# Cross-attention with a routed FFN: context taken two steps ahead, and quantised rows turned by DMA transposes

**Profile.** How to read it: one execution, slowest core, us unless ns; L and a number is a source line. 1 busy time by engine, 2 the same in 40 slices (tenths; PEclk the granted TensorE clock), 3 DMA queues, 4 the chain that set the end, 5 groups by cost and what they waited for, 6 DMA issues and landing times.

```text
span 2296.2 us, 48199 instructions
## 1 busy us (share of the span) xinstructions
PE 2226.0 (97%) x16408; PEld 1888.1 (82%) x16408; DVE 1353.6 (59%) x2901; ACT 1126.0 (49%) x2684; POOL 742.1 (32%) x837
## 2 busy tenths in 40 slices
PE   6899999999999999999989999999998999999999
PEld 4788888888888888888867899999997888888887
DVE  4456666666666666665657476667666643443433
ACT  2566676666667666666664255555553110110100
POOL 1134434444444344444424133223322411211110
PEclk9899999999999999999979999999999999999999
DMA  4011211211212112112144577677767532322121
GB/s 128 23 58 46 63 51 50 67 47 53 61 44 62 51 50 67 48 53 63 38 122 122 167 246 244 224 236 249 242 222 240 167 105 73 92 73 92 55 73 37
DMA packets 167642, 241.35 MB, mean 105 GB/s; under 512 B 52416, under 2 KB 98496, under 8 KB 167584
## 3 DMA queue, kind: packets, MB, share of 16 engines
q1 hardware_dynamic: 149408, 194.36, 26.4%
q0 software_dynamic: 18176, 46.21, 6.9%
HBM read 193.11 MB, written 47.41 MB: 105 GB/s over the span
## 4 chain that ended last, share of the span: by engine, by line
PE 94%; DVE 2%; DMA 2%; ACT 1%; SPq 1%; issue 1%; POOL 0%; ACTq 0%; DVEq 0%; POOLq 0%
PE prep_ps L55 37%; PE s_ps L55 21%; PE pt_ps L1084 8%; PE pt_ps L55 8%; PE s_ps L1075 4%; PE tail_ps L1095 4%; PE tail_ps L55 2%; PE prep_ps L1034 2%; PE prep_ps L1059 1%; PE tail_ps L1122 1%; PE tail_ps L1112 1%; PE tail_ps L1101 1%; PE prep_ps L1064 1%; ACT xnT L975 1%; PE tail_ps L1350 1%
## 5 line engine op out<-in xcount | busy, mean ns | idle before, releaser
L55 PE MATMUL prep_ps<-wkvT,ctxT 128*125 128x512 f32 x1152 | 300.7, 411 | 4.2 <-DVE ctxT L668 3.8
L713 DVE TENSOR_REDUCE neg_max<-s_ps 112x2 f32<-112x750 f32 x256 | 237.7, 930 | 104.5 <-PE s_ps L1075 104.5
L55 PE MATMUL prep_ps<-ctxT,wkvT 128*128 128x376 f32 x1536 | 294.8, 341 | 1.3 <-DVE kT L698 1.3
L960 ACT ACTIVATE pT<-pt_ps 125x448 f32<-125x448 f32 x384 | 210.3, 548 | 163.2 <-PE pt_ps L1084 140.5
L953 ACT ACTIVATE probs<-s_ps,neg_max 112x375 f32<-112x375 f32 x512 | 289.3, 583 | 0.8 <-DVE neg_max L713 0.8
L55 PEld LDWEIGHTS prep_ps<-ctxT,wkvT 128*128 128x128 f32 x1536 | 258.7, 188 | 1.9 <-DVE kT L698 1.6
L55 PEld LDWEIGHTS prep_ps<-wkvT,ctxT 128*125 128x125 f32 x1152 | 212.2, 191 | 56.4 <-DVE ctxT L668 3.1
L1084 PEld LDWEIGHTS pt_ps<-ident,probs 112*125 112x125 f32 x1536 | 217.1, 192 | 43.3 <-issue 13.8
L1591 POOL DMA_INDIRECT picked<-expert_rows,rows x112 | 111.0, 991 | 433.6 <-DVE total L1703 360.1
L1084 PE MATMUL pt_ps<-ident,probs 112*125 112x112 f32 x1536 | 241.6, 280 | 4.8 <-ACT pT L960 4.6
L1335 POOL DMA_INDIRECT xg<-xn_rows,slots x64 | 126.9, 1983 | 304.1 <-DMA slots<-slot_tokens 274.0
(11 more groups left out here) (239 smaller groups left out, 4549.6 us busy)
## 6 DMA issues: line engine op xcount, KB each, us to landing
ctx_in<-in_ctx_dram SPq DMA_DIRECT2D x32, 750.0 KB
gate_in<-in_L_ffn_w_gate_dram SPq DMA_DIRECT2D x32, 704.0 KB, 4.7
up_in<-in_L_ffn_w_up_dram SPq DMA_DIRECT2D x32, 704.0 KB, 6.2
down_in<-in_L_ffn_w_down_dram SPq DMA_DIRECT2D x32, 512.0 KB, 7.1
expert_rows<-y SPq DMA_DIRECT2D x32, 512.0 KB, 2.7
x_in<-in_x_dram SPq DMA_DIRECT2D x32, 224.0 KB, 2.6
x_res<-in_x_dram SPq DMA_DIRECT2D x32, 224.0 KB, 2.7
base_rows<-base SPq DMA_DIRECT2D x32, 224.0 KB
```

What stands on the lines that cost most here:

```text
L55: done = nc.tensor.matmul(out, left[i], right[j], start=first and n == 0, stop=last and n == 2)
L713: dve.tensor_reduce(neg_max[:, 2 * p:2 * p + 2], s_ps[0:N, two, 0:M], axis=AX.X, op=ALU.max, negate=True).then_inc(max_ready, 1)
L960: act.activation(pT[u // KM % 2][:, u % KM, :], pt_ps[0:KP, 0:HG * N], ACT.Copy).then_inc(pt_done, 1)
```

**Starting point.**

| stretch, us | TensorE busy | VectorE | ScalarE | GpSimd | granted clock |
|---|---|---|---|---|---|
| 0 to 60 (weights, batch 0) | 38.5 | 26.9 | 15.5 | 6.3 | 0.93 |
| 500 to 1000 (steps) | 493.0 | 326.0 | 344.4 | 217.4 | 1.00 |
| 1100 to 1200 (steps end) | 88.8 | 60.7 | 66.9 | 35.4 | 0.85 |
| 1300 to 1800 (experts) | 492.8 | 340.4 | 255.2 | 146.0 | 0.99 |
| whole span, 2296.2 | 2226.0 (97%) | 1353.6 | 1126.0 | 742.1 | |

**Task.**

```python
def _qdq(x):   # per row
    s = jnp.maximum(jnp.max(jnp.abs(x), axis=-1, keepdims=True) / 127.0, 1e-08)
    return jnp.clip(jnp.round(x / s), -127.0, 127.0) * s
q = _qdq(x) @ _qdq(wq).T + bq              # x: layernormed rows
k, v = jnp.split(cond @ wkv.T + bkv, 2, axis=-1)
attn = softmax(q k^T * scale);  o = attn v
out = _qdq(o) @ _qdq(wp).T + bp
x = x + attention(layernorm(x), ctx)
x = x + ffn(layernorm(x))                  # rms norm, router, top 4 of 32, experts of up to 256 rows, shared expert
```

**Change tried.**

- The context's transposes are of batch s+2 in step s (before: s+1); their result has two sets of buffers, and the kernel's start prepares the context of batch 1 as well.
- xq and oq are no longer transposed on TensorE and copied by ScalarE; SyncE issues a DMA transpose from SBUF to SBUF for each.
- The lists of all engines are new, SyncE's too, and the counts of the two PSUM banks follow, since the preparing turns are now 13.

```diff
     ORDER = {
-        "tensor": ("ctx0 o ctx1 S0 ctx2 xnT ctx3 logits v1 T0 S1 pos T1 v0 T2 k3 T3 S2 PV0 T4 k2 T5 k0 T6 oqT S3 T7 "
-                   "xqT wp T8 v2 T9 PV1 q T10 k1 T11 PV2 qT PV3").split(),
-        "vector": ("o_sums ctx0 o ctx1 M0 ctx2 ctx3 M1 logits LN r_sum r_probs r_top r_id r_expert ln_mv r_chosen "
-                   "r_mask o_top p_pick o_scale M2 p_slot M3 o_inv k3 x_norm M4 x_top p_valid p_row x_scale p_drop1 "
-                   "x_inv p_drop2 M5 k2 M6 k0 M7 wp x1 p_drop3 x1_stats p_int x1_mv h q xn p_next k1 qT").split(),
-        "scalar": ("ctx0 ctx1 ctx2 xnT ctx3 E0 logits E1 T0 T1 v1 E2 E3 v0 T2 k3 T3 T4 E4 k2 T5 E5 PV0 T6 oqT k0 T7 "
-                   "xqT E6 T8 E7 v2 T9 PV1 rms T10 k1 T11 PV2 qT PV3").split(),
-        "gpsimd": ("o o_int x_res ln_mv x_int x1_mv base q rms scatter").split(),
+        "tensor": ("S0 xnT v1 o S1 T0 logits T1 v0 T2 ctx0 S2 PV0 T3 v2 T4 ctx1 S3 pos T5 k3 T6 ctx2 wp T7 k2 T8 PV1 q "
+                   "T9 k0 T10 PV2 qT T11 k1 ctx3 PV3").split(),
+        "vector": ("M0 o_sums M1 LN ln_mv o M2 logits M3 o_top x_norm r_sum x_top r_probs M4 x_scale r_top o_scale M5 "
+                   "o_inv ctx0 r_id r_expert r_chosen r_mask M6 M7 ctx1 p_pick x_inv p_slot p_valid k3 ctx2 wp x1 "
+                   "x1_stats x1_mv k2 p_row h p_drop1 p_drop2 q p_drop3 k0 p_int xn p_next qT k1 ctx3").split(),
+        "scalar": ("xnT E0 E1 T0 E2 logits v1 T1 E3 T2 v0 ctx0 T3 PV0 E4 E5 v2 T4 ctx1 T5 E6 k3 T6 E7 ctx2 T7 T8 k2 "
+                   "rms T9 PV1 k0 T10 T11 PV2 qT k1 ctx3 PV3").split(),
+        "gpsimd": ("x_res o ln_mv o_int x_int x1_mv q rms base scatter").split(),
     }
...
-    SHIFT = {"prep": 1, "attend": 0, "tail": -1, "route": -2}
+    SHIFT = {"ctx": 2, "prep": 1, "attend": 0, "tail": -1, "route": -2}
...
-    ctxT = [sb(f"ctxT{i}", [P, DC, MP], F32R) for i in range(2)]
+    ctxT = [None, [sb(f"ctxT1{i}", [P, DC, MP], F32R) for i in range(2)]]
...
+    ctxT[0] = [sb(f"ctxT0{i}", [P, DC, MP], F32R) for i in range(2)]
...
         def store(name, b):
             rows = bass.ds(b * N, N)
-            if name == "xres":
+            if name == "xqT":
+                settled(sp, xq_ready, b + 1)
+                settled(sp, prep_full, turn("q", b - 1)[2])
+                sp.dma_start_transpose(xqT[:, :, :], xq[:, :]).then_inc(xqT_ready, 16)
+            elif name == "oqT":
+                settled(sp, oq_ready, b + 1)
+                settled(sp, tail_full, tail_count("wp", b - 1))
+                sp.dma_start_transpose(oqT[:, :, :], oq[:, :]).then_inc(oqT_ready, 16)
+            elif name == "xres":
...
-        with sp.Fori(1, B - 3) as i:
-            load(i + 3)
-            for name, b in (("xres", i + 1), ("xnT", i - 1), ("rt", i - 1), ("base", i), ("xn", i)):
-                store(name, b)
+        with sp.Fori(1, 29) as i:
+            store("xres", i)
+            load_ctx(i + 3)
+            load_x(i + 2)
+            store("oqT", i)
+            store("xnT", i - 1)
+            store("xqT", i + 2)
+            store("xn", i)
+            store("rt", i - 1)
+            store("base", i)
...
             elif name == "x_int":
-                settled(pool, prep_full, turn("xqT", b - 1)[2])
+                settled(pool, xqT_ready, b * 16)
                 settled(pool, x_scaled, b * 2 + 2)
                 integers(xh, x_inv, xq, x_rounded, b * 2, xq_ready)
             elif name == "o_int":
+                settled(pool, oqT_ready, b * 16)
                 settled(pool, o_quant, b * 2 + 2)
                 integers(o, o_inv, oq, o_rounded, b * 2, oq_ready)
...
-            elif name == "xqT":
-                pe.wait_ge(xq_ready, b + 1)
-                out = ps[:, 0:DC * N // 2].bitcast(BF16)
-                for c in range(DC):
-                    last = nc.tensor.transpose(out[:, c * N:(c + 1) * N], xq[:, c * P:(c + 1) * P], identb[0:N, 0:N])
-                last.then_inc(prep_full, 1)
             elif name == "q":
-                pe.wait_ge(prep_done[turn("xqT", b)[0]], turn("xqT", b)[1] + 1)
+                pe.wait_ge(xqT_ready, b * 16 + 16)
...
-            elif name == "oqT":
-                pe.wait_ge(oq_ready, b + 1)
-                out = tail_ps[:, 0:DC * N // 2].bitcast(BF16)
-                for c in range(DC):
-                    last = nc.tensor.transpose(out[:, c * N:(c + 1) * N], oq[:, c * P:(c + 1) * P], identb[0:N, 0:N])
-                last.then_inc(tail_full, 1)
             elif name == "wp":
-                pe.wait_ge(oqT_ready, b + 1)
+                pe.wait_ge(oqT_ready, b * 16 + 16)
```

More of the change, by code:

```diff
@@ L272 @@
+        "scalar": ("xnT E0 E1 T0 E2 logits v1 T1 E3 T2 v0 ctx0 T3 PV0 E4 E5 v2 T4 ctx1 T5 E6 k3 T6 E7 ctx2 T7 T8 k2 "
+                   "rms T9 PV1 k0 T10 T11 PV2 qT k1 ctx3 PV3").split(),
+        "gpsimd": ("x_res o ln_mv o_int x_int x1_mv q rms base scatter").split(),
     }
+    PREPARE = ("ctx0@0 ctx1@0 ctx2@0 ctx3@0 v1@0 v0@0 k3@0 k2@0 k0@0 v2@0 q@0 ctx0@1 ctx1@1 k1@0 ctx2@1 qT@0 ctx3@1").split()
     FINAL = {
-        "sync": ("hx hgate xnT@29 hgu1 hd1 hgu2 hd2 xres@31 w0 base@30 xn@30 rt@29 xnT@30 hgu3 base@31 hd3 xn@31 hgu4 "
-                 "rt@30 xnT@31 hd4 rt@31 hgu5 hd5 hbase slots0 w1 slots1 hstore").split(),
[3 rows of a table removed]
-                   "G7 D5 U7 D6 G8 D7 U8 G9 D8 U9 G10 D9 U10 prep0 D10").split(),
[9 rows of a table removed]
-                   "H9 H10 R0 R1 Y0 Y1 Y2 Y3").split(),
[3 rows of a table removed]
-                   "L4 Wd3 xnT@31 L5 Wg4 Wu4 logits@31 L6 Wd4 L7 Wg5 Wu5 Wd5 L8 L9 L10 R0 R1").split(),
@@ L294 @@
-        "gpsimd": ("x_res@30 o@30 o_int@30 x1_mv@30 base@30 rms@30 o@31 x_res@31 o_int@31 scatter@29 x1_mv@31 base@31 "
+        "sync": ("hx hgate hgu1 xnT@29 oqT@30 hd1 hgu2 xres@31 base@30 rt@29 hd2 xn@30 w0 xnT@30 oqT@31 hgu3 base@31 "
+                 "rt@30 hd3 xn@31 xnT@31 hgu4 rt@31 hd4 hgu5 slots0 hd5 hbase slots1 w1 hstore").split(),
[3 rows of a table added]
+                   "D7 U8 G9 D8 U9 G10 D9 U10 prep0 D10").split(),
[9 rows of a table added]
+                   "Wd5 H7 H8 H9 H10 R0 R1 Y0 Y1 Y2 Y3").split(),
[3 rows of a table added]
+                   "L4 logits@31 Wg4 Wu4 L5 Wd4 L6 Wg5 Wu5 Wd5 L7 L8 L9 L10 R0 R1").split(),
@@ L295 @@
+        "gpsimd": ("x_res@30 o@30 o_int@30 x1_mv@30 base@30 rms@30 x_res@31 scatter@29 o@31 o_int@31 x1_mv@31 base@31 "
                    "rms@31 scatter@30 scatter@31 gather0 gather1").split(),
     }
-    PREP_TURNS = {"xqT", "q", "qT"} | {f"ctx{i}" for i in range(DC)} | {f"k{i}" for i in range(NG)} | {f"v{i}" for i in range(KM)}
+    PREP_TURNS = {"q", "qT"} | {f"ctx{i}" for i in range(DC)} | {f"k{i}" for i in range(NG)} | {f"v{i}" for i in range(KM)}
     PREP = PREP_TURNS | {"LN", "ln_mv", "x_norm", "x_top", "x_scale", "x_inv", "x_int"}
@@ L299 @@
     ATTEND = {f"{n}{i}" for n, count in (("S", NG), ("M", H // 2), ("E", H // 2), ("T", NG * KM), ("PV", NG)) for i in range(count)}
-    TAIL_TURNS, ROUTE_TURNS = ["o", "oqT", "wp"], ["xnT", "logits", "pos"]
+    TAIL_TURNS, ROUTE_TURNS = ["o", "wp"], ["xnT", "logits", "pos"]
     ROUTE = set(ROUTE_TURNS) | {"r_sum", "r_probs", "r_top", "r_id", "r_expert", "r_chosen", "r_mask", "p_pick", "p_slot", "p_valid",
                                 "p_row", "p_drop1", "p_drop2", "p_drop3", "p_int", "p_next", "scatter"}
-    SHIFT = {"prep": 1, "attend": 0, "tail": -1, "route": -2}
+    SHIFT = {"ctx": 2, "prep": 1, "attend": 0, "tail": -1, "route": -2}
@@ L390, in attention @@
     o_top_ready, o_quant, o_rounded = sem("o_top_ready"), sem("o_quant"), sem("o_rounded")
-    rstd_step, rstd_ready, xq_ready, q_ready = sem("rstd_step"), sem("rstd_ready"), sem("xq_ready"), sem("q_ready")
+    rstd_step, rstd_ready, xq_ready, xqT_ready, q_ready = (
+        sem(n) for n in ("rstd_step", "rstd_ready", "xq_ready", "xqT_ready", "q_ready"))
     prep_full, prep_hi = sem("prep_full"), sem("prep_hi")
@@ L413, in kind @@
     def kind(name):
[L414 removed]
+        return "ctx" if name[:3] == "ctx" else "prep" if name in PREP else "attend" if name in ATTEND else "route" if name in ROUTE else "tail"
     def steps(eng, order, stage, loop_entered=None, after_step0=None):
@@ L423, in step @@
                     stage(name, s + shift, (k + shift) % 2)
-        step(0, 0, ("prep", "attend"))
+        step(0, 0, ("ctx", "prep", "attend"))
         if after_step0:
             after_step0()
-        step(1, 1, ("prep", "attend", "tail"))
-        step(2, 0, ("prep", "attend", "tail", "route"))
+        step(1, 1, ("ctx", "prep", "attend", "tail"))
+        step(2, 0, ("ctx", "prep", "attend", "tail", "route"))
         with eng.Fori(0, (B - 4) // 2) as i:
@@ L432, in steps @@
             for k in range(2):
-                step(i * 2 + (3 + k), 1 - k, ("prep", "attend", "tail", "route"))
+                step(i * 2 + (3 + k), 1 - k, ("ctx", "prep", "attend", "tail", "route"))
         if loop_entered:
@@ L444, in final @@
                 others(name)
```

(198 more changed lines are left out.)

15 lines of the change are left out of this document (3 added, 12 removed), and 30 rows, old and new, of the table FINAL.

**Forecast.** TensorE bounds the kernel's middle, at 35.30 us a step; about 1.0 us saved against q's wait of 1.4 to 1.9 nets +0.4 to +0.9 us in 31 steps. Forecast 2315 us, range 2264 to 2385.

**Outcome.** The kernel now needs 14.6% more time.

The changed kernel took 2632.2 us (median of 4 runs, 2630.24 to 2636.15) against 2298.12 us before: ratio 1.1458, 95% interval 1.1444 to 1.1473, 334 us slower. The profiled span went from 2296.2 to 2631.5 us.

The account below looks back on a forecast made before the run.

Parts of the forecast that it names:

- v1 now stands between them, so this wait should go as well: Logits in each step: their wait for ScalarE's copy of xnT, mostly 0.48 us a step, 18.2 us in 30 steps, goes.
- The context transposes only move: TensorE's queue: the context transposes change place, counted with neither saving nor cost.
- the way of xq over the DMA: Transposing transfer of xq ahead of q, with its wait on SyncE: 3.5 to 4 us, so q waits 1.4 to 1.9.
- The prediction's sum left 2.1 us for it: From S3 on: xq ready after 6.7 us, TensorE at q after 8.8, so 2.1 us left for the transfer.
- the work up to x_inv: From the start of S3: S3, two row maxima, ctx1's low part, p_pick and x_inv, about 4.2 us, before GpSimd's passes.
- TensorE's way from S3 to q: Old durations added in TensorE's new order from the start of S3: it reaches q after 8.8 us.
- TensorE's saving: Transposes of oq (0.29 us) and xq (0.19 us) and the logits' wait leave TensorE's queue: about 1.0 us a step.
- transposes without a wait: Strongest way to the other side: transposes land within about 2 us of xq, q waits for nothing, time 2268 us.

**Why the prediction was wrong.**

It forecast 2315 us, a loss of 0.7%, and put it down to the DMA transposes. The measured loss is 14.5%, and the transposes have no part in it: a kernel that keeps them, with two loads issued otherwise, was 0.6% faster than the one before. That the change was slower at all, as forecast, is luck.

**The main cause is the load of x.** In the new order SyncE issues it behind the store of the normalised rows xn, for which it waits, and directly behind the context load; it was issued 0.4 us before VectorE wanted it, and landed after 10.4 us (before: 2.6). LN, the layer norm that reads x, stands ahead of `o` in VectorE's list (in the step shown LN ran at 654.82 and `o` behind it at 655.82), and TensorE's logits (the router's product) go to the PSUM bank that `o` has to be read from first: TensorE waited 270 us in all. With nothing changed but the load of x, moved up right behind the transpose of xq, the time fell from 2632.2 to 2387.55 us. With the context load also issued as 112 and 13 partitions it took 2283.74 us. So these two loads account for the whole loss, and the lists of the four computing engines with the transposes are a small gain.

**The step of the prediction that failed** is "v1 now stands between them, so this wait should go as well": with v1, a third of the value projection, put between ScalarE's copy of xnT and the logits, it put the logits' wait at nothing. It looked only at the old releaser, that copy. In the new lists the logits also follow `o` closely, and `o` follows LN; the prediction never asked when LN's input arrives. It could have been read from the profile before and the diff. There the load of x was issued at 545.15 us, as soon as VectorE had read the old x (544.92), for an LN that came with the next step, at 533.61 plus 35.30, so 23.8 us ahead:

```profile
533.61 0.68 DVE L673 BATCH_NORM_STATS2 ln_stats<-x_in 112x6 f32<-112x512 f32 x1
...
544.37 0.55 DVE L680 TENSOR_SCALAR xh<-x_in,ln_mv,ln_rstd 112x512 f32<-112x512 f32 x1
```

```profile
545.15 0.34 SPq L482 DMA_DIRECT2D x_in<-in_x_dram  x1
```

The new list puts LN three places into the step, and the load behind stores that wait until the end of the step before. The wait grew from 0.48 us a step to 9.3 (270.0 in 29 waits).

**A second step failed behind it**: "The context transposes only move" put nothing on their load. The last of the four now ends a step, and the first one for the next batch comes 11.1 us later (656.33 to 667.40, with x loaded early). The one buffer can be loaded only in between, and the context, issued 2.4 us into that time, took 9.9 us: TensorE waited 72.3 us in 28 steps. In the changed kernel, with its longer wait for x, it did not wait for the context.

**The term that was mis-sized** is the way of xq over the DMA, "3.5 to 4 us as my estimate". No run shows that: it was 2.3 us from issue to landing, and q waited for nothing in the steps. The prediction's sum left 2.1 us for it. More was left, since xq was ready 5.8 us after the start of S3, the last scores, and not 6.7: the work up to x_inv took 3.4 us, not 4.2. TensorE's way from S3 to q, 8.8 us in the sum, was right: 8.74 measured.

**What held**: TensorE's saving, forecast as about 1.0 us a step. With both loads in time the mean step was 34.41 us against 35.30, 0.9 less; no run separates the two terms of it. Over the 28 steps of the loop this run gains 24.85 us, but the start loses 1.91 and the end 5.84, so the span is 17.1 us shorter, and the time is not the 2268 us that the prediction gave for transposes without a wait. At the end TensorE stands 13.55 us for ScalarE's probabilities, and ScalarE ahead of them stood 11.71 us (5.09 before) for a load of the shared expert's weights:

```profile
1149.62 1.06 ACT L228 ACTIVATE qg<-qg_in 128x1024 fp32r<-128x1024 f32 x1 [11.71 <-DMA qu_in<-in_L_ffn_sw_up_dram]
```

So this looks like a third load that comes late; no run took it apart.

**What a wait costs beyond itself**: in the step of the changed kernel that is shown, TensorE's granted clock fell from 1.00 (645 to 649 us) to 0.50 (651 to 660) while it stood, and the work behind the wait ran at 0.50 too, which made it 3.26 us longer, on top of 8.55. A sum of waits alone would have missed about a quarter of that step's loss.

**Why the loads were slow**: with x loaded early and only the context coming in, the share of the loads' queue was 32.7% of 16 engines, at 128 GB/s, and in the changed kernel x, issued behind it, landed after 10.4 us. Exchanging the two issues brought x from 10.4 to 5.4 us and the time to 2456.72; splitting the context by partitions raised the rate to 292 GB/s at a share of 0.99 and brought x to 7.1 us and the time to 2544.06 (one run each). Why 125 partitions in one transfer come in at about a third, and 112 and 13 in two at up to 0.99, no run shows.

**What to carry to other kernels.**

When a list of one engine is reordered, check for every stage that moved up where its input comes from, DMA included: the distance from the issue of the load to its first use, and what stands ahead of the load in the issuing queue and waits. Such a wait can go on to what stands behind it in the list: here VectorE's 312.9 us ahead of a small normalisation became TensorE's 270.0 ahead of the logits. Ask the same of a single buffer: how long it lies between its last read and its next first read, against the time of the load. And a load that comes in at a low DMA share, like the one of 125 partitions here at 32.7%, can be worth two transfers: the split saved 88 us with x issued late and 104 us with x issued early.

What the place of one issue can be worth, the run with x early shows: the load of x some 13 us earlier in SyncE's queue took 245 us off.

**What was not expected of the hardware.**

- A DMA transpose of 112 x 512 bfloat16 from SBUF to SBUF took 1.19 to 1.20 us of SyncE and landed 2.3 to 2.4 us after issue (medians), no later than the 224 KB load of x in the kernel before with 2.6.
- A 750 KB load over 125 partitions came in at 32.7% of the 16 engines' time and 128 GB/s (x early, 663 to 667 us), and in the changed kernel a 224 KB load issued behind it took 10.4 us.
